# A second buffer for the output block ahead of its turn and for the gated product, with later turns

## The chip, the cores and the metric

The kernel runs on one core of a Trainium2 chip. The metric is the time of one execution on the device in microseconds. The kernel before took 4769.27 us (median of three runs, 4766.73 to 4771.13).

## What is computed

The reference is one two-layer network on `x` of shape (4, 1024, 1024). Layer 0 and layer 1 each begin with a bidirectional linear scan over the sequence (`_bi_wkv`); layer 0 then has one linear map, and layer 1 a mixture of experts with a shared branch:

```python
x = x + (wkv(x, side, side, w0, u0) @ (weight * scale).T + bias)          # layer 0
r = wkv(x, side, side, w1, u1)                                            # layer 1
flat = rmsnorm(r) * norm_w                                                # 4096 tokens, 1024 channels
top4, ids = softmax-top-4 of (flat @ router_w.T)                          # 32 experts
routed = sum over the 4 of weight * (silu(flat @ w1g) * (flat @ w1u)) @ w2
shared = (silu(flat @ sg) * (flat @ su)) @ sd
out = x + r + routed + shared
```

## The kernel before

The five engines run programs written out by hand, which wait for each other on semaphores. An engine executes its program in order: an instruction that waits holds back all that stand behind it on the same engine.

**Stages.** First come the scans of 8 of the 32 units alone, with the weights split into a high and a low part (0 to 302.60 us). Then the 4096 tokens are worked through in eight halves of 512 tokens (`h` = 0 to 7), beside the scans of the other units in halves 0 to 5. Then 149 tiles of 128 routed tokens go through the experts (from 2093.50 us).

**One half** has 32 steps. In step `i` TensorE (PE) computes one product: 24 matmuls of 128x512 into one PSUM bank (`product`, line 1573), of which a bank is reused after four products. In steps 0 to 15 the eight products of the linear map of half `h` (`STEP_L`) alternate with the eight products of the shared branch's last matrix of half `h - 1` (`STEP_D`: 3, 5, 7, 9, 12, 13, 14, 15). Steps 16 to 31 are the gate and up products of half `h`.

**The output blocks.** For each `STEP_D` product, block `o` = 0 to 7, VectorE (DVE) adds the residual one step later and writes `OV` (`down`, line 1364). PE turns `OV` by four transposes into `OUT_BANK` after the product of step `TURN_AT[o]` (`out_by_token`, line 1616); ScalarE (ACT) copies the bank in step `COPY_AT[o]` into one of two buffers `RS_OF` (`out_copy`, line 857); SyncE (SP) stores that buffer in step `COPY_AT[o] + 1` (`store_out`, line 502). `OV` is one buffer, so `down` of a block waits until the block before has been turned (`o_tr`). A turn waits until the copy of the block before has emptied `OUT_BANK` (`o_copy`).

**The gated product.** In steps 16 to 31 DVE multiplies the gate (line 1334) with the up product into the same `OV` (`gated_up`, line 1340); ACT takes the high part (`act_hi`, line 851), DVE the low part a step later (`split_act_lo`, line 1345), always ahead of the next `gated_up` in DVE's program.

**The squares.** PE sums the squares of the eight blocks of the half (`square_sums`, line 1589): block 6 in step 13, block 7 in step 14. In both steps a turn of the half before, if there is one, stands ahead of it. ACT makes the squares of blocks 6 and 7 in its step 13 (line 881). Its step 13 stands behind the store of the scan's gated result, which waits for DVE's line 1059.

**Between steps 15 and 16** the half is normalized. After the product of step 15, PE has one turn and then, for eight blocks in a row, a transposition and a product with the router's weights (`by_token`, lines 1600 and 1602). ACT's step 15 computes the root's logarithm and exponential (lines 889, 891); its step 16 begins with the output copy due then, if there is one, and goes on to the high parts of the eight normalized blocks (line 896) and the copies of the turned blocks (line 861). DVE's step 16 is: the root (lines 1369 to 1377), normalize blocks 0 and 1 (line 1386), low part of block 0 (line 1350, waits for ACT's line 896), `down` of output block 7, the next residual (line 1422), then normalize block 2, and so on. Product 16 needs the low parts. After product 16 PE transposes the logits (line 1609).

**After the last half** the last eight `STEP_D` products run alone (`tail`), interleaved with turns, copies and the split of the first expert's weights.

**GpSimd (POOL)** issues DMAs whose descriptors it writes itself into the scratch of `SCRATCH` bytes: the accumulations of the scans (line 644), 128 puts of routing entries (line 620; 112 in halves 6 and 7, 16 later), and for each expert tile a gather (line 600) and an accumulation into the output (line 610). Up to four turns of four puts may be under way (`PUTS`).

Of the kernel before, what the change touches and what calls it, by code (L numbers as in the profile page):

```python
# [8 lines left out]
P = 128  # L9
CB = CH // P  # L10
# [3 lines left out]
HALF = SEQ // 2  # L14
# [4 lines left out]
UNITS_PER_HALF = BLOCKS // HALVES  # L19
STEPS = FILLS_PER_UNIT * UNITS_PER_HALF  # L20
ALONE = 2 * UNITS_PER_HALF
SCRATCH = 4096

ROUTED_TILES = TOK * TOPK // P + EXPERTS
LIST_TILES = ROUTED_TILES + 2
# [12 lines left out]

STEP_L = (0, 1, 2, 4, 6, 8, 10, 11)
STEP_D = (3, 5, 7, 9, 12, 13, 14, 15)  # L40
TURN_AT = (5, 7, 9, 11, 13, 14, 15, 17)
COPY_AT = (6, 8, 10, 12, 14, 15, 17, 18)
SQUARE_AT = (3, 4, 5, 7, 9, 11, 13, 13)
SUM_AT = (5, 5, 6, 8, 10, 12, 13, 14)
FOLDED = 6
# [19 lines left out]
def turn_step(o):  # L65

    return TURN_AT[o]


def copy_step(o):  # L70
    return COPY_AT[o]

# [6 lines left out]
def store_step(o):  # L79
    return COPY_AT[o] + 1  # L80

# [17 lines left out]
def adaln_moe(nc, x_t, side_t, cond, w_all, u_all, lin_sb, norm_w, router_t, shared_w, expert_w, out):  # L99
    f32, f32r, bf16 = mybir.dt.float32, mybir.dt.float32r, mybir.dt.bfloat16  # L100
    i32, u32 = mybir.dt.int32, mybir.dt.uint32
    ALU, ACT, AX = mybir.AluOpType, mybir.ActivationFunctionType, mybir.AxisListType
# [9 lines left out]
    with ctx:  # L112
        def sb(name, cols, dt=f32):
            return ctx.enter_context(nc.sbuf_tensor(name, [P, cols], dt))
# [10 lines left out]
        chi, clo, zhi, zlo, ahi_s, alo_s = (halves[:, i * OP:(i + 1) * OP] for i in range(6))  # L125
# [24 lines left out]
        RES = work[:, SCAN:part0]  # L150
        neg_ident = RES[:, 0:P]
        Z0, Z1, SQ, RS, OV, R, SG, XL0, XL1, RL0, RL1 = (work[:, part0 + i * HALF:part0 + (i + 1) * HALF] for i in range(11))
        more = sb("more", 4 * HALF)
        RL2, RL3, RS1, SQ1 = (more[:, i * HALF:(i + 1) * HALF] for i in range(4))
        XL, RL, Z, T = [Z0, Z1, XL0, XL1], [RL0, RL1, RL2, RL3], [Z0, Z1], SQ
        RS_OF, SQ_OF = [RS, RS1], [SQ, SQ1]


        stage = work[:, 0:EW]
# [32 lines left out]
        ident = sb("ident", P)  # L192
# [14 lines left out]
        bank = lambda i: ps[i // 2][:, (i % 2) * 512:(i % 2) * 512 + 512]  # L207
        Z_BANK, OUT_BANK, SUM_BANK, LOGIT_BANK = (bank(i) for i in range(4, 8))
# [6 lines left out]
        s = {}  # L215
# [33 lines left out]
        def wait(eng, name, value):  # L249

            if not (isinstance(value, int) and value <= 0):
                eng.wait_ge(s[name], value)
# [39 lines left out]
        def summed(h, o):  # L292
            return (h + 1) * STEPS + ((o if final(h) else step_d(o)) - CB + 1)

        def scaled_gate(h, j):
            return h * STEPS + (CB + 2 * j + 1)
# [411 lines left out]
        def _(sc):  # L708
# [138 lines left out]
            def act_hi(h, j):  # L847
                sc.wait_ge(s["read_out"], scaled_gate(h, j) + 1)
                if j == 0:
                    wait(sc, "product", h * STEPS + CB)  # L850
                sc.activation(ahi_s[:, j * HALF:(j + 1) * HALF], OV, ACT.Copy).then_inc(s["a_hi_s"], 1)

            def out_copy(h, o):
                sc.wait_ge(s["o_tr"], h * CB + (o + 2))
# [9 lines left out]
            def fill(h, i, first, prev, next_):  # L864
                if prev and i == 0:
                    act_hi(h - 1, CB - 1)
                if not before_all(h):
# [38 lines left out]
                    for j in range(CB - 1):  # L906
                        if i == step_g(j) + 2:
                            act_hi(h, j)
# [19 lines left out]
            def tail():  # L928
                act_hi(HALVES - 1, CB - 1)
                sc.wait_ge(s["z_out"], 16 * HALVES)  # L930
                for o in range(CB):
                    if o == 4:
                        sc.wait_ge(s["product"], HALVES * STEPS - CB)
                    split_part_hi(0, o // 2, parts(o // 2)[o % 2])
                    if o:
                        out_copy(HALVES - 1, o - 1)
                    if o == CB - 1:
                        split_x(0, after=False)
                out_copy(HALVES - 1, CB - 1)
                sc.wait_ge(s["product"], HALVES * STEPS)  # L940
                for q in range(4, GROUPS):
                    split_part_hi(0, q, parts(q)[0])
# [75 lines left out]
        def _(ve):  # L1018
# [306 lines left out]
            def await_product(h, k):  # L1325
                ve.wait_ge(s["product"], h * STEPS + (k + 1))

            def gated_up(h, j):

                k = CB + 2 * j  # L1330
                ve.wait_ge(s["silu_sig"], h * CB + (j + 1))
                if j == 0:
                    ve.wait_ge(s["r_set"], h + 1)
                ve.tensor_tensor(T, bank(k % 4), SG, ALU.mult).then_inc(s["read_out"], 1)
                ve.wait_ge(s["read_out"], scaled_gate(h, j))
                await_product(h, k + 1)
                wait(ve, "a_lo_s", h * CB + j)
                if j == 0:
                    ve.wait_ge(s["o_tr"], h * CB + 1)
                ve.tensor_tensor(OV, bank((k + 1) % 4), T, ALU.mult).then_inc(s["read_out"], 1)  # L1340

            def split_act_lo(h, j):
                ve.wait_ge(s["a_hi_s"], h * CB + (j + 1))
                part = slice(j * HALF, (j + 1) * HALF)
                ve.tensor_tensor(alo_s[:, part], OV, ahi_s[:, part].bitcast(f32), ALU.subtract).then_inc(s["a_lo_s"], 1)

            def split_z_lo(h, o):
                ve.wait_ge(s["z_hi"], h * CB + (o + 1))
# [8 lines left out]
            def down(h, o, k, hk):  # L1357

                await_product(hk, k)
                if o == 0:  # L1360
                    ve.wait_ge(s["a_lo_s"], (h + 1) * CB)
                ve.wait_ge(s["o_tr"], h * CB + (o + 1))
                ve.wait_ge(s["res"], h * CB + (o + 1))
                ve.tensor_tensor(OV, bank(k % 4), RES[:, o * HALF:(o + 1) * HALF], ALU.add).then_inc(s["read_out"], 1)

            def root(h):

# [22 lines left out]
            def fill(h, i, first, prev, next_):  # L1390
# [3 lines left out]
                if prev and i == 0:  # L1394
                    gated_up(h - 1, CB - 1)
                if prev and i == 1:
                    split_act_lo(h - 1, CB - 1)
                if not before_all(h):
# [33 lines left out]
                    for j in range(CB - 1):  # L1432
                        if i == step_g(j) + 2:
                            gated_up(h, j)
                        if i == step_g(j) + 3:
                            split_act_lo(h, j)
# [13 lines left out]
            def tail():  # L1450
                gated_up(HALVES - 1, CB - 1)
                split_act_lo(HALVES - 1, CB - 1)
                for o in range(CB):
                    split_part_lo(0, o // 2, o % 2)
                    if o == CB - 1:
                        split_x(0)
                    down(HALVES - 1, o, o - CB, HALVES)
                for q in range(4, GROUPS):
                    split_part_lo(0, q, 0)
# [68 lines left out]
        def _(pe):  # L1528
# [16 lines left out]
            with pe.Fori(0, 2 * UNITS_PER_HALF) as u:  # L1545
                for m in range(4):
                    pe.wait_ge(s["split_hi"], u * 4 + (m + 1))
                    pe.wait_ge(s["split_lo"], u * 4 + (m + 1))
                    for j in range(2):
                        part = slice(j * HALF, (j + 1) * HALF)  # L1550
                        pe.matmul(ps[m % 2][:, part], ident[:, :], raw_w[m][:, part], start=True, stop=False)
                        last = pe.matmul(ps[m % 2][:, part], neg_ident,
                                         split_w[m][:, 2 * j * HALF:(2 * j + 1) * HALF].bitcast(f32), start=False, stop=True)
# [58 lines left out]
            def out_by_token(h, o):  # L1612
                pe.wait_ge(s["read_out"], summed(h, o))
                pe.wait_ge(s["o_copy"], h * CB + (o + 1))
                for t in range(HT):
                    last = pe.transpose(OUT_BANK[:, t * P:(t + 1) * P], OV[:, t * P:(t + 1) * P], ident[:, :])  # L1616
                last.then_inc(s["o_tr"], 1)

            def count_chosen(t0, t1, phase, before_each):
# [190 lines left out]
```

## Time and profile before

| | |
|---|---|
| runs | 4766.73, 4769.27, 4771.13 us |
| profiled execution | 4768.73 us; its span, first to last instruction, 4767.0 us |
| PE | 4449.3 us busy (93%) |
| DVE | 2546.6 us busy (53%) |
| ACT | 1796.5 us busy (38%) |
| POOL | 826.4 us busy (17%) |
| mean granted clock of TensorE | 0.968 |
| halves 1 to 5 | 498.47 to 1513.02 us |
| halves 6 and 7 | 1513.02 to 2040.46 us |
| last products, expert tiles | 2040.46 to 2093.50 us, and from there to the end |

A busy share is a mean over stages that have different limits, so the table only says where to look; the rows that the prediction rests on are in a section below. Matmuls are pipelined, so that PE is counted busy while it runs at a slower clock too.

### The profile page before, as it was taken

To read this page: it belongs to the slowest core of one execution; us is meant where nothing else is said; L and a number is where in the kernel's file an instruction comes from. 1 tells how busy PE (TensorE), PEld (TensorE's weight loads), DVE (VectorE), ACT (ScalarE), POOL (GpSimd) and SP (SyncE) were. 2 spreads that over 40 slices of the span, in tenths; PEclk is the share of its full clock that TensorE was granted. 3 is DMA by queue.
4 is the path that set the end of the run, shared out by engine and by line. 5 is a ranking of instruction groups with operands and counts; after the bars stand their busy time and mean duration, and the time that the engine had idled before them with its cause. 6 is when DMAs were issued, how large, how long until landed. Compare 5 with 4: busy or idle time off the path is not lost.

```text
span 4767.0 us, 60811 instructions
## 1 busy us (share of the span) xinstructions
PE 4449.3 (93%) x19790; PEld 3535.3 (74%) x19793; DVE 2546.6 (53%) x2723; ACT 1796.5 (38%) x2596; POOL 826.4 (17%) x1011
## 2 busy tenths in 40 slices
PE   6777999999999955999999999999999999999999
PEld 2245777877778734778888888888888888888887
DVE  8999999999998521433142342433432143333432
ACT  5665556555554311232132232433432143222331
POOL 1011201111111053101111111111211112111211
PEclk9898999999999977999999999999999999999999
DMA  6676878988878633564253453655644245444443
GB/s 228 253 267 208 291 262 264 306 277 282 270 251 309 220 104 115 193 247 129 60 164 92 131 166 95 203 152 155 205 123 111 58 145 185 107 114 113 143 130 62
DMA packets 253974, 857.06 MB, mean 180 GB/s; under 512 B 28832, under 2 KB 61728, under 8 KB 229024
## 3 DMA queue, kind: packets, MB, share of 16 engines
q1 hardware_dynamic: 172944, 572.77, 33.8%
q0 software_dynamic: 53776, 182.09, 17.8%
q10 hardware_dynamic: 27136, 100.67, 5.6%
q8 instruction: 68, 1.11, 0.1%
q14 instruction: 50, 0.41, 0.0%
HBM read 652.40 MB, written 181.01 MB: 175 GB/s over the span
## 4 chain that ended last, share of the span: by engine, by line
PE 54%; DMA 1%; issue 1%; DVE 1%; ACT 0%; POOL 0%; POOLq 0%; DVEq 0%; ACTq 0%
PE ps L1716 33%; PE ps L1730 16%; PE ps L1649 3%; PE ps L1705 1%; DMA work<-rows_dram,row_idx 1%; PE ps L1573 1%; DVE halves L1467 0%; ACT halves L948 0%; DMA out<-work,add_idx 0%; DVE work L1494 0%; PE ps L1616 0%; POOL acc L595 0%; POOL out L610 0%; POOLq L594 0%; DVE halves L1472 0%
## 5 line engine op out<-in xcount | busy, mean ns | idle before, releaser
L1716 PE MATMUL ps<-halves 128*128 128x512 f32 x7152 | 1696.7, 393 | 3.5 <-DVE halves L1472 2.7
L1573 PE MATMUL ps<-halves 128*128 128x512 f32 x6144 | 1460.0, 396 | 120.5 <-issue 110.1
L1716 PEld LDWEIGHTS ps<-halves 128*128 128x128 f32 x7152 | 1337.2, 189 | 279.0 <-DVE halves L1472 3.1
L1573 PEld LDWEIGHTS ps<-halves 128*128 128x128 f32 x6144 | 1162.4, 190 | 397.8 <-issue 154.9
L1730 PE MATMUL ps<-halves 128*128 128x512 f32 x3576 | 834.9, 389 | 1.3 <-DVE halves L1488 1.3
L1730 PEld LDWEIGHTS ps<-halves 128*128 128x128 f32 x3576 | 671.3, 188 | 140.8 <-DVE halves L1488 1.6
L1472 DVE TENSOR_TENSOR halves<-ps,halves 128x1024 fp32r<-128x1024 f32 x150 | 183.7, 1224 | 912.7 <-ACT halves L948 912.7
L610 POOL DMA_INDIRECT out<-work,add_idx x149 | 249.8, 1676 | 1414.0 <-DVE work L1494 1214.3
L1467 DVE TENSOR_TENSOR halves<-work,halves 128x1024 fp32r<-128x1024 f32 (+1 forms) x320 | 440.1, 1432 | 85.5 <-ACT halves L952 85.5
L948 ACT ACTIVATE halves<-ps 128x1024 fp32r<-128x1024 f32 x150 | 154.0, 1027 | 871.9 <-PE ps L1716 871.9
L952 ACT ACTIVATE halves<-work 128x1024 fp32r<-128x1024 f32 (+1 forms) x320 | 369.2, 1229 | 70.2 <-PE ps L1730 57.2
L1488 DVE TENSOR_TENSOR halves<-ps,halves 128x256 fp32r<-128x256 f32 x298 | 112.2, 418 | 491.8 <-ACT halves L980 491.8
L980 ACT ACTIVATE halves<-ps 128x256 fp32r<-128x256 f32 x298 | 98.4, 382 | 542.1 <-PE ps L1705 542.1
L1494 DVE TENSOR_SCALAR work<-ps,acc 128x512 f32<-128x512 f32 x149 | 111.5, 748 | 270.0 <-PE ps L1730 258.6
L986 ACT ACTIVATE work<-ps,acc 128x512 f32<-128x512 f32 x149 | 102.1, 685 | 401.9 <-PE ps L1730 380.5
L629 POOL TENSOR_SCALAR work<-work 128x1024 f32<-128x1024 f32 x33 | 105.3, 3190 | 701.0 <-DMA work<-side_t 698.7
L600 POOL DMA_INDIRECT work<-rows_dram,row_idx x151 | 152.0, 1006 | 123.2 <-POOL row_idx L596 69.7
L1649 PE MATMUL ps<-ident,work 128*128 128x128 f32 x1200 | 159.0, 277 | 13.3 <-DMA work<-rows_dram,row_idx 13.3
L620 POOL DMA_INDIRECT slots_dram<-acc x128 | 123.5, 965 | 239.3 <-DVE acc L1230 200.9
L1103 DVE TENSOR_TENSOR_SCAN work<-decay,edge_in,work 128x1024 f32<-128x1024 f32 x64 | 155.1, 2424 | 0.0
L1075 DVE TENSOR_TENSOR_SCAN work<-decay,work 128x1024 f32<-128x1024 f32 x64 | 151.3, 2365 | 1.4 <-DMA second<-work 1.4
L1086 DVE TENSOR_TENSOR_SCAN work<-decay,edge_in,work 128x1024 f32<-128x1024 f32 x64 | 149.6, 2337 | 3.1 <-ACT edge_in L747 3.1
(205 smaller groups left out, 3626.2 us busy)
## 6 DMA issues: line engine op xcount, KB each, us to landing
halves<-split_dram SPq DMA_DIRECT2D x512, 512.0 KB
work<-expert_w SPq DMA_DIRECT2D x192, 1024.0 KB, 4.8
split_dram<-halves ACTq DMA_DIRECT2D x32, 1024.0 KB, 4.9
plain<-shared_w SPq DMA_DIRECT2D x32, 512.0 KB, 3.3
gated_dram<-work ACTq DMA_DIRECT2D x32, 512.0 KB, 4.5
work<-side_t ACTq DMA_DIRECT2D x32, 512.0 KB, 5.8
work<-x_t ACTq DMA_DIRECT2D x32, 512.0 KB, 4.1
ratio_dram<-second ACTq DMA_DIRECT2D x32, 512.0 KB, 5.2
```

What stands on the lines that cost most here:

```text
L600: pool.indirect_dma_start(hx, None, rows_dram[:, :], bass.IndirectOffsetOnAxis(row_idx[:, :].bitcast(u32), 0)).then_inc(s["rows_in"], 16)
L610: pool.indirect_dma_start(out[:, :], bass.IndirectOffsetOnAxis(add_idx[:, :].bitcast(u32), 0), y, None, compute_op=ALU.add).then_inc(s["y_ ...
L948: sc.activation(xhi, ps_xt[:, :], ACT.Copy).then_inc(s["x_hi"], 1)
L952: sc.activation(whi[q][:, part], staged(q, part), ACT.Copy).then_inc(s["w1_hi" if q < 4 else "w2_hi"], 1)
L1075: ve.tensor_tensor_scan(G, d, EKV, 0.0, ALU.mult, ALU.add).then_inc(s["nf"], 1)
L1103: ve.tensor_tensor_scan(G[:, ::-1], d, G[:, ::-1], edge_in[:, 1:2], ALU.mult, ALU.add).then_inc(s["nb"], 1)
L1467: ve.tensor_tensor(wlo[q][:, part], staged(q, part), whi[q][:, part].bitcast(f32), ALU.subtract)\
L1472: ve.tensor_tensor(xlo, ps_xt[:, :], xhi.bitcast(f32), ALU.subtract).then_inc(s["x_lo"], 1)
L1573: last = pe.matmul(bank(k % 4), w, op[:, part], start=(c == 0 and w is w_hi and op is hi), stop=(c == CB - 1 and w is w_lo))
L1649: last = pe.transpose(ps_xt[:, c * P:(c + 1) * P], hx[:, c * P:(c + 1) * P], ident[:, :])
L1716: last = pe.matmul(ps_h[:, a * 512:a * 512 + 512], xp[:, xk * P:(xk + 1) * P], wp[:, rhs], start=(xk == 0 and xp is xhi and wp is whi[q]), ...
L1730: last = pe.matmul(ps_y[:, h * 512:h * 512 + 512], ap_[:, (q * 2 + k) * P:(q * 2 + k + 1) * P], wp[:, rhs:rhs + 512], start=(q == 0 and k ...
```

## The change

A buffer `more_ov` of 512 columns (2 KB in each partition) is added, and `OV_OF = [OV, more_ov]` is used in turn: block `o` of `down` and product `j` of `gated_up` use buffer `o % 2` or `j % 2`. The waits are loosened by one block: `down` waits for the turn of block `o - 2`, `gated_up` for the low part of `j - 2`; for `j` = 0 and 1 it waits for all turns of the half before. In `TURN_AT` blocks 4, 5 and 6 go from steps 13, 14, 15 to 14, 15, 16. In `COPY_AT` blocks 4 and 5 go from steps 14 and 15 to 15 and 16, and with them their stores, from SP's steps 15 and 16 to 16 and 17; the copy of block 6 stays in step 17 and that of block 7 in step 18. The steps of the squares and of their sums stay. The scratch for descriptors shrinks from 4096 to 2048 bytes.

```diff
-SCRATCH = 4096
+SCRATCH = 2048
...
-TURN_AT = (5, 7, 9, 11, 13, 14, 15, 17)
-COPY_AT = (6, 8, 10, 12, 14, 15, 17, 18)
+TURN_AT = (5, 7, 9, 11, 14, 15, 16, 17)
+COPY_AT = (6, 8, 10, 12, 15, 16, 17, 18)
...
+        OV_OF = [OV, sb("more_ov", HALF)[:, :]]
...
-                sc.activation(ahi_s[:, j * HALF:(j + 1) * HALF], OV, ACT.Copy).then_inc(s["a_hi_s"], 1)
+                sc.activation(ahi_s[:, j * HALF:(j + 1) * HALF], OV_OF[j % 2], ACT.Copy).then_inc(s["a_hi_s"], 1)
...
-                wait(ve, "a_lo_s", h * CB + j)
-                if j == 0:
+                if j >= 2:
+                    ve.wait_ge(s["a_lo_s"], h * CB + j - 1)
+                if j < 2:
                     ve.wait_ge(s["o_tr"], h * CB + 1)
-                ve.tensor_tensor(OV, bank((k + 1) % 4), T, ALU.mult).then_inc(s["read_out"], 1)
+                ve.tensor_tensor(OV_OF[j % 2], bank((k + 1) % 4), T, ALU.mult).then_inc(s["read_out"], 1)
...
-                ve.tensor_tensor(alo_s[:, part], OV, ahi_s[:, part].bitcast(f32), ALU.subtract).then_inc(s["a_lo_s"], 1)
+                ve.tensor_tensor(alo_s[:, part], OV_OF[j % 2], ahi_s[:, part].bitcast(f32), ALU.subtract).then_inc(s["a_lo_s"], 1)
...
-                ve.wait_ge(s["o_tr"], h * CB + (o + 1))
+                wait(ve, "o_tr", h * CB + o)
...
-                ve.tensor_tensor(OV, bank(k % 4), RES[:, o * HALF:(o + 1) * HALF], ALU.add).then_inc(s["read_out"], 1)
+                ve.tensor_tensor(OV_OF[o % 2], bank(k % 4), RES[:, o * HALF:(o + 1) * HALF], ALU.add).then_inc(s["read_out"], 1)
...
-                    last = pe.transpose(OUT_BANK[:, t * P:(t + 1) * P], OV[:, t * P:(t + 1) * P], ident[:, :])
+                    last = pe.transpose(OUT_BANK[:, t * P:(t + 1) * P], OV_OF[o % 2][:, t * P:(t + 1) * P], ident[:, :])
```

## Rows read from the trace of the kernel before

**Rows 1.** Windows, by stage: busy us and instructions by engine, PEclk, DMA share, GB/s

```profile
498.47:1513.02 1014.55, 983.63 (x4292) 772.71 (x4290) 955.26 (x829) 578.74 (x812) 149.06 (x80) 0.99 0.83 277
1513.02:1707.38 194.36, 194.22 (x861) 153.52 (x862) 118.19 (x178) 64.36 (x105) 17.75 (x17) 1.00 0.70 236
1707.38:2040.46 333.08, 223.37 (x875) 163.19 (x874) 72.72 (x150) 57.53 (x92) 116.43 (x123) 0.78 0.41 132
...
2093.50:4767.00 2673.50, 2646.28 (x12516) 2210.52 (x12516) 925.17 (x1206) 786.80 (x1207) 479.02 (x745) 0.99 0.46 132
```

**Rows 2.** Waits of PE: line, whom it waited for, us in total, times, longest

```profile
PE ps L1573 <- issue: 110.1, 54, 4.3
...
PE ps L1616 <- DVE work L1364: 17.6, 6, 3.8
```

**Rows 3.** Line 1364, DVE idle before it until: us, times

```profile
  PE ps L1616: 43.6, 10
```

**Rows 4.** Timeline, step 13 of half 2: start, us, engine line [idle before <-releaser]

```profile
784.64 1.23 DVE L1059 TENSOR_TENSOR work<-work 128x1024 f32<-128x1024 f32 x1
...
786.52 0.66 PE L1616 MATMUL ps<-ident,work 128*128 128x128 f32 x4 [2.03 <-DVE work L1364]
786.83 0.63 ACT L881 ACTIVATE work<-plain 128x512 f32<-128x512 f32 x1 [2.99 <-DVE work L1059]
...
787.52 1.12 PE L1589 MATMUL ps<-work,ones 128*128 128x512 f32 x2 [0.34 <-ACT work L881]
```

**Rows 5.** Timeline of PE, the product of step 14 in halves 2 and 4

```profile
788.08 6.05 PE L1573 MATMUL ps<-halves 128*128 128x512 f32 x24
...
1192.64 7.49 PE L1573 MATMUL ps<-halves 128*128 128x512 f32 x24
```

**Rows 6.** Windows over step 14 of halves 2 and 4, columns as in rows 1

```profile
787.50:794.40 6.90, 6.88 (x30) 5.37 (x31) 6.86 (x7) 4.34 (x5) 2.80 (x1) 1.00 0.85 292
1191.90:1200.40 8.50, 8.50 (x30) 6.25 (x31) 8.43 (x8) 4.29 (x5) 4.28 (x2) 0.80 0.73 270
```

**Rows 7.** Timeline, half 6, from the end of step 14 into the normalization

```profile
1599.39 0.60 ACT L857 ACTIVATE more<-ps 128x512 f32<-128x512 f32 x1 [6.17 <-PE ps L1616]
...
1604.74 1.29 ACT L896 ACTIVATE halves<-work 128x512 fp32r<-128x512 f32 x2 [3.13 <-DVE work L1386]
...
1605.40 0.69 DVE L1350 TENSOR_TENSOR halves<-work,halves 128x512 fp32r<-128x512 f32 x1
1605.51 0.60 PE L1616 MATMUL ps<-ident,work 128*128 128x128 f32 x4
...
1606.20 0.69 DVE L1364 TENSOR_TENSOR work<-ps,work 128x512 f32<-128x512 f32 x1
...
1606.93 0.75 DVE L1422 SCALAR_TENSOR_TENSOR work<-work,lsb,plain 128x512 f32<-128x512 f32 x1
...
1607.63 0.75 DVE L1386 SCALAR_TENSOR_TENSOR work<-plain,nrm,work 128x512 f32<-128x512 f32 x1
...
1609.01 0.66 PE L1600 MATMUL ps<-ident,work 128*128 128x128 f32 x4
```

**Rows 8.** Timeline, half 2, turn ahead of the normalization and third transposition in it

```profile
800.74 0.60 PE L1616 MATMUL ps<-ident,work 128*128 128x128 f32 x4
...
804.74 0.66 PE L1600 MATMUL ps<-ident,work 128*128 128x128 f32 x4 [0.25 <-DVE work L1386]
```

**Rows 9.** Timeline, half 6, a turn between two products

```profile
1629.91 0.60 PE L1616 MATMUL ps<-ident,work 128*128 128x128 f32 x4
...
1630.27 2.08 PE L1573 MATMUL ps<-halves 128*128 128x512 f32 x8
```

**Rows 10.** Timeline, the last turn of all

```profile
2092.11 0.66 PE L1616 MATMUL ps<-ident,work 128*128 128x128 f32 x4 [3.46 <-DVE work L1364]
```

**Rows 11.** Line 502, the stores of the output blocks

```profile
DMA to landing us min/median/max: 2.3/6.0/11.6
```

**Rows 12.** Waits of POOL ahead of the puts of line 620

```profile
POOL slots_dram L620 <- issue: 38.4, 126, 0.3
```

## Prediction

> **What bounds the kernel now.** I read the windows by stage first: the change acts in halves 1 to 7, so I want to know which engine is late there. In halves 1 to 5 both large engines are nearly full, PE with 983.6 and DVE with 955.3 of 1014.6 us; in half 6 PE is busy 194.2 of 194.4 us and DVE only 118.2; the expert tiles, more than half of the span, are PE's and hold none of the edited lines [rows 1]. So a wait of DVE taken away in halves 6 and 7 buys nothing unless PE was waiting too. Second, PE's waits: the turns waited 17.6 us in six places for `down` [rows 2]; that is what the change is aimed at. Third, the other side: DVE stood 43.6 us in ten places until a turn freed `OV` [rows 3], nearly all of it where PE is full. Fourth, the timeline where these waits stand, and what is late right behind each.
>
> **Part 1, the wait of turn 4 in step 13.** Five of the six waits are here, one in each of halves 1 to 5 (2.0 to 3.8 us, 14.1 us together); the sixth is the last turn of all, 3.46 us [rows 10]. In half 2 the turn of block 4 starts at 786.52 after 2.03 us, released by DVE's `down`. The reader should look one row further: the sum of squares, next in PE's program, waits another 0.34 us for ACT's square, which starts at 786.83 because ACT stood behind DVE's line 1059 [rows 4]. The change moves the turn out of step 13, the sum stays. The sum then starts when the square is done, 787.52 as before, and so does product 14. The stall changes its name from `down` to the square and keeps its end: gain 0, bounds 0 and 14.1 us (if nothing held the sum). The turn itself was free there, because it ran inside this wait.
>
> **Part 2, PE colder in halves 2 and 3.** In half 2 PE now is idle from the end of product 13 to the sum: 2.03 + 0.66 + 0.34 = 3.0 us without the turn in between [rows 4]. In half 4 a wait of about that length (turn and 0.34 us included) was followed by a granted clock of 0.80 on the mean of step 14, that is a stretch at the lower level (1.2 GHz), against 1.00 in half 2; product 14 took 7.49 us there and 6.05 in half 2 [rows 5, 6]. I take the dip also for halves 2 and 3, which escaped it: 2 x (7.49 - 6.05) = 2.9 us. Bounds: 0, and 5 x 1.44 = 7.2 us.
>
> **Part 3, the turn that leaves step 13 for step 16.** Steps 14 and 15 keep one turn each (4 and 5 for 5 and 6), step 13 loses one, step 16 gains turn 6. A turn between two products delays the second by 1630.27 - 1629.91 = 0.36 us [rows 9]. In halves 6 and 7 PE is full in both steps and the sum is zero. In halves 1 to 5 step 13 gave it for nothing and PE runs product upon product after step 16, so 5 x 0.36 = 1.8 us. Bounds 0 and 7 x 0.36 = 2.5.
>
> **Part 4, the copy of block 5 at the head of ACT's step 16.** Each instruction of a moved step counts, and this one lands in front of something that is waited for. In half 6 the turn ahead of the normalization starts at 1605.51; ACT made the high part of block 0 already at 1604.74, during product 15 [rows 7]. Now that turn is block 5's, its copy is due in ACT's step 16, ahead of line 896, and ACT waits for the turn as it did in step 15 (1599.39, released by the turn) [rows 7]. From the start of the turn: turn 0.60, copy 0.60, high part 0.64 (line 896 took 1.29 for two), then on DVE low part 0.69, `down` to residual 0.73, residual to normalize 0.70, normalize block 2 0.75: 4.71 us; neighbours in the rows overlap by some hundredths, so 4.65 [rows 7]. PE's third transposition needs block 2. It began 1609.01 - 1605.51 = 3.50 us after the turn, with PE unbroken; now 4.65, that is 1.15 us late. Rows 7 stand for halves 1, 4, 5, 6 and 7 (3.50 or 3.51 us); in halves 2 and 3 DVE was late already and it began after 4.00 us [rows 8], so 0.65. From there PE sets the pace in both versions, so nothing is caught up: 5 x 1.15 + 2 x 0.65 = 7.05 us. Bounds: 0 if ACT's delay is hidden, and 13.8 if the whole shift of the high part passes on, 7 x (1605.51 + 0.60 + 0.60 - 1604.74).
>
> **Part 5, what costs nothing.** The gated product: the low part of `j - 1` stands ahead of product `j` in DVE's own program, so the wait taken away had long been met; its cover is that order. The earlier `down` in halves 6 and 7: PE is full [rows 1], what is late next is the product itself. The last products: `down` of blocks 1 to 6 comes earlier, but the last one stands in DVE's program behind the split of the first expert's tokens, which needs the copy after the last but one turn; the 3.46 us stay [rows 10]. The copy of block 4, in ACT's step 15 for 14, meets the turn of step 14 just where the copy of block 5 did. The stores of blocks 4 and 5 come one step later on SP, behind the loads of that step's weights and, for block 5, directly ahead of block 6's store and the 2 MB store of the rows; the copy of block 7 needs block 5's buffer back, one product (6.05) and one turn (0.60) after that store is now issued [rows 5, 7], and a store landed after 6.0 us on the median, 11.6 at most [rows 11]. At most 11.6 - 6.65 = 5.0 us of ACT's wait in a half, usually none: 0, bounds 0 and 5.0.
>
> **Part 6, the scratch.** The puts followed each other with gaps that were never over 0.3 us [rows 12], and with 112 in a row; no put waited for room at 4096 bytes. I take 0 at 2048. In a sentence for itself: the Trainium skill (DMA: Bandwidth & Descriptors, sections Terms and The descriptor swizzle) gives a descriptor 16 bytes and a 128-partition transfer nine of them for each engine and direction, by which, as an estimate, 2048 bytes hold 14 such DMAs in flight where this kernel allows 16 puts; a ring that fills would make the sum 0 to the price of the fourth rival. No run here shows how full the ring gets.
>
> **The sum**: 0 + 2.9 + 1.8 + 7.05 = 11.75 us on the profiled execution's 4768.73 gives 4780.5; the median stands 0.54 above it, so **4781 us**, 0.25% slower. A measurement of this kernel can tell about 0.2%, 9.5 us, from no change.
>
> **The rivals.** First, **the change works as drawn** (faster): the waits of turn 4 really go. Place: step 13 of halves 1 to 5; price 14.1 us, 4755; it decides if ACT's square can start before `down` is done. Against it: the 2.99 us that ACT waits for line 1059, and the 0.34 us that the sum waits after the turn [rows 4]. Second, **halves 1 to 5 swallow it** (no change): DVE is busy 94% there [rows 1], and if DVE alone sets their length, the late normalization falls into PE's own waits. Then only halves 6 and 7 pay, 2 x 1.15 = 2.3: 4771.6. Against it: DVE itself stands in that chain (its low part waits for ACT), so it is late by the same time. That the second buffer for the gated product does nothing is part of this case. Third, **the store of block 5 is late** and ACT's step 18 holds the gated product: in three of seven halves up to 3 x 5.0 = 15 us more, 4785 to 4796. Fourth, **POOL waits for the smaller ring**. In half 7 PE crept for long stretches with no releaser shown (110.1 us in 54 gaps) [rows 2], which is why half 7 takes 333 us and half 6 takes 194 [rows 1]; POOL's 116.4 us in half 7, most of it puts, run beside it. If each of the 28 early turns of four puts had to wait one landing, up to 6.0 us [rows 11], PE would creep up to 28 x 6.0 = 168 us longer: 4781 to 4950. Against it: the gaps of 0.3 [rows 12].
>
> **How the numbers follow.** My sum: 0.57, of 4774 to 4790, three quarters of it over the bound. The first rival 0.13, the second 0.21, the third 0.04, the fourth 0.05. Slower by over 0.2%: 0.43 + 0.04 + 0.05 = 0.52; within: 0.14 + 0.21 = 0.35; faster: 0.13. The range leaves out the first and the fourth rival (0.18). Its low end takes the second rival's 4771.6 with half of the stall of step 13 saved, 4764; its high end takes the upper bounds of parts 2, 3 and 4 together, 7.2 + 2.5 + 13.8 = 23.5, 4793. The likeliest case alone is 4774 to 4790.
>
> **What would show it.** In the profile after: ACT's line 896 starts in each of halves 1 to 7 behind a copy (857) that waited for the turn, and the third transposition comes 4.65 us after that turn; the sum of squares in step 13 waits for line 881 about 3 us in halves 1 to 5, and PE's waits of line 1616 for line 1364 shrink from 17.6 to 3.5; DVE's 43.6 us of line 1364 on turns vanish and PE stays as full in half 6; the puts keep gaps of 0.3. I am wrong if product 14 starts earlier against DVE's line 1059 than it did, if the distance stays at 3.5 us, or if half 7 changes by more than two microseconds.

## The result and the profile after

The changed kernel takes 4777.93 us (median; the kernel before 4766.21 on the same chips): 1.0023 of the time before, interval 1.0018 to 1.0029. It is slower by 11.7 us. The span of the profiled execution is 4778.6 us against 4767.0, 11.6 us more, so the two traces differ by as much as the medians. All lines of the code stand one or two further down: the product is line 1575 (1573 before), the turn 1618, the sum of squares 1591, the transposition of a normalized block 1602, `down` 1366, DVE's low part 1352 and normalize 1388, ACT's square 882, copy 858 and high part 897.

First the windows by stage (columns as in rows 1): halves 1 to 5, half 6, half 7, and all that follows.

```profile
499.30:1525.10 1025.80, 986.55 (x4292) 775.50 (x4291) 953.83 (x829) 578.00 (x812) 148.79 (x81) 0.98 0.83 274
1525.10:1720.50 195.40, 194.26 (x861) 153.54 (x862) 118.17 (x178) 64.15 (x105) 17.73 (x17) 1.00 0.69 235
1720.50:2052.40 331.90, 220.20 (x876) 161.55 (x875) 72.51 (x150) 57.20 (x92) 116.34 (x123) 0.79 0.41 133
2052.40:4778.60 2726.20, 2694.48 (x12749) 2250.11 (x12747) 942.81 (x1225) 801.02 (x1225) 481.55 (x748) 0.99 0.47 134
```

Halves 1 to 5 took 1014.55 us [rows 1] and take 1025.80: 11.25 us of the 11.6. Half 6 is longer by 1.04 (194.36 before), half 7 shorter by 1.2 (333.08 before). Of DVE's busy time nothing was added (955.26 before, 953.83 after); what grew is the time in which it stands. The rest of the difference lies ahead of half 1, which begins 0.8 us later.

Second, PE's waits (line, whom it waited for, us in total, times, longest), which answer rows 2:

```profile
PE ps L1575 <- issue: 110.5, 51, 4.3
...
PE ps L1591 <- ACT work L882: 31.4, 6, 11.7
...
PE ps L1618 <- DVE more_ov L1366: 3.5, 1, 3.5
...
PE ps L1618 <- DVE work L1366: 0.7, 1, 0.7
```

The waits of the turn for `down` are gone but for the last turn of all and one of 0.7 us: the change does what it says. In their place stands the sum of squares, 31.4 us. In the kernel before its line was:

```profile
PE ps L1589 <- ACT work L881: 13.1, 5, 11.7
```

The wait of 11.7 us lies in half 0 and is in both kernels. The other four were 0.34 us each; now they are five, one in step 13 of each of halves 1 to 5, 3.2 to 4.8 us long and 19.7 us in all.

Third, DVE's side: what it waited for ahead of line 1366 (us, times), against rows 3, and the one wait of DVE that is new:

```profile
  PE ps L1575: 51.2, 13
  PE ps L1618: 13.1, 4
...
DVE halves L1352 <- ACT halves L897: 13.2, 7, 1.9
```

The 43.6 us on turns have become 13.1, but `down` now waits 51.2 us for the product itself, for which the kernel before has this line:

```profile
  PE ps L1573: 24.0, 5
```

In all it is 64.3 us for 67.6 before. The buffer let DVE come sooner to a place where there was nothing yet to do. The low part, line 1352, waits 1.9 us in each of seven halves for ACT's high part.

Fourth, the places. The timeline of step 13 in half 2, against rows 4:

```profile
788.48 1.23 DVE L1060 TENSOR_TENSOR work<-work 128x1024 f32<-128x1024 f32 x1
...
790.68 0.63 ACT L882 ACTIVATE work<-plain 128x512 f32<-128x512 f32 x1 [2.99 <-DVE work L1060]
...
791.36 2.07 PE L1591 MATMUL ps<-work,ones 128*128 128x512 f32 x2 [4.77 <-ACT work L882]
...
792.44 1.41 PE L1575 MATMUL ps<-halves 128*128 128x512 f32 x1
```

The same two links as in rows 4: ACT stands behind DVE's line 1060 (1059 before) for 2.99 us, and PE behind ACT. No turn breaks the wait any more, and it is 4.77 us in one piece. It ends where it ended: the sum starts 2.88 us after the start of DVE's line in both kernels. The sum itself then takes 2.07 us where it took 1.12, and the window over step 14 that follows it (columns as in rows 1; rows 6 had a granted clock of 1.00 there) shows the clock:

```profile
792.30:801.50 9.20, 9.20 (x31) 6.89 (x30) 7.75 (x8) 3.48 (x4) 4.26 (x2) 0.71 0.58 189
```

PE is busy for all of the 9.20 us at a mean granted clock of 0.71, that is for a part of it at the lower level of 1.2 GHz. This step took 6.78 us before and takes 9.19.

And the normalization of half 6, against rows 7:

```profile
1617.12 0.60 PE L1618 MATMUL ps<-ident,more_ov 128*128 128x128 f32 x4
...
1617.76 0.60 ACT L858 ACTIVATE more<-ps 128x512 f32<-128x512 f32 x1 [4.54 <-PE ps L1618]
...
1618.25 1.14 ACT L897 ACTIVATE halves<-work 128x512 fp32r<-128x512 f32 x2
1618.90 0.69 DVE L1352 TENSOR_TENSOR halves<-work,halves 128x512 fp32r<-128x512 f32 x1 [1.93 <-ACT halves L897]
...
1619.51 0.68 DVE L1366 TENSOR_TENSOR more_ov<-ps,work 128x512 f32<-128x512 f32 x1
...
1620.23 0.75 DVE L1424 SCALAR_TENSOR_TENSOR work<-work,lsb,plain 128x512 f32<-128x512 f32 x1
1620.90 0.75 DVE L1388 SCALAR_TENSOR_TENSOR work<-plain,nrm,work 128x512 f32<-128x512 f32 x1
...
1621.70 0.66 PE L1602 MATMUL ps<-ident,work 128*128 128x128 f32 x4 [1.01 <-DVE work L1388]
```

ACT stood 4.54 us at the copy of block 5, in front of the high part, and from the turn (1617.12) to the third transposition (1621.70) it is now 4.58 us; it was 3.50. PE waits 1.01 us for it. All seven halves show 4.58.

A table of the steps, worked out from the start of each product to the start of the next in the traces (us; steps 13 to 16 added over halves 1 to 5), holds all kernels that follow. "Same order" are the eight kernels whose turns and copies in these steps stand as before (before itself, e1, e5 to e9, e12): their scatter tells what one profile is worth. Halves 1 to 5 as a whole took 1011.0 to 1016.2 us in these eight, 1025.8 after the change, 1018.4 in e2, and 1021.7 in e3 and in e4.

| kernel | step 13 | step 14 | step 15 | step 16 | 13 to 16 | half 6 | half 7 |
|---|---|---|---|---|---|---|---|
| before | 53.4 | 36.8 | 94.8 | 29.7 | 214.8 | 194.4 | 333.1 |
| same order, lowest to highest | 51.5 to 55.2 | 36.8 to 40.3 | 93.8 to 94.8 | 29.7 | 214.8 to 218.0 | 194.4 | 325.9 to 333.1 (without e7 to e9, e12) |
| after | 54.5 | 42.6 | 99.1 | 31.9 | 228.1 | 195.5 | 331.9 |
| e2, copy behind | 54.9 | 40.5 | 93.7 | 31.9 | 221.0 | 194.4 | 332.0 |
| e3, square early | 31.7 | 33.9 | 130.5 | 31.9 | 228.1 | 195.5 | 333.3 |
| e4, both | 31.7 | 33.9 | 127.6 | 31.9 | 225.1 | 194.4 | 331.2 |
| e10, light before | 35.0 | 33.9 | 93.7 | 29.7 | 192.3 | 194.4 | 326.4 |
| e11, light after | 33.0 | 33.9 | 99.1 | 31.9 | 197.9 | 195.5 | 329.1 |

### The profile page after: what moved, and what is told of

It reads as the page before. It is cut to its first block, busy times and chain, and to the rows that moved or that the text cites. A ratio compares the mean times of both kernels' runs of the same rounds, so it can differ in the third digit from the quotient of the medians.

```text
span 4778.6 us, 60803 instructions
## 1 busy us (share of the span) xinstructions
PE 4453.6 (93%) x19790; PEld 3538.5 (74%) x19793; DVE 2545.0 (53%) x2723; ACT 1795.2 (38%) x2596; POOL 826.5 (17%) x1011
## 3 DMA queue, kind: packets, MB, share of 16 engines
q8 instruction: 68, 1.11, 0.1%
## 4 chain that ended last, share of the span: by engine, by line
PE 75%; DVE 8%; issue 6%; DMA 2%; ACT 0%; POOL 0%; ACTq 0%; DVEq 0%; POOLq 0%
PE ps L1718 33%; PE ps L1575 19%; PE ps L1732 16%; PE ps L1651 3%; PE ps L1604 1%; PE ps L1707 1%; DVE work L1087 1%; DMA work<-rows_dram,row_idx 1%; DVE work L1078 1%; PE ps L1602 1%; DVE work L1076 1%; DVE work L1104 1%; DMA second<-work 1%; DMA work<-side_t 0%; DVE work L1100 0%
## 5 line engine op out<-in xcount | busy, mean ns | idle before, releaser
L1651 PE MATMUL ps<-ident,work 128*128 128x128 f32 x1200 | 159.0, 277 | 12.6 <-DMA work<-rows_dram,row_idx 12.6
```

The costliest lines, as they stand in the source:

```text
L1651: last = pe.transpose(ps_xt[:, c * P:(c + 1) * P], hx[:, c * P:(c + 1) * P], ident[:, :])
```

## The experiments

**The buffers alone.** The changed kernel with the old order of turns and copies:

```
-TURN_AT = (5, 7, 9, 11, 14, 15, 16, 17)
-COPY_AT = (6, 8, 10, 12, 15, 16, 17, 18)
+TURN_AT = (5, 7, 9, 11, 13, 14, 15, 17)
+COPY_AT = (6, 8, 10, 12, 14, 15, 17, 18)
```

> The change's two buffers and its 2048 bytes of scratch, with the turns and copies of blocks 4 to 6 in the steps of the kernel before. My theory (the whole loss comes from the moved turns and copies, the buffers and the scratch are worth nothing): ratio to before 1.000, within 0.9995 to 1.0005; step 15 takes 18.75 us (19.25 in halves 2 and 3) and the third transposition comes 3.5 to 4.0 us after its turn, as before; turn 4 still ends a wait of step 13, because its down comes as late as product 13 lets it. Rival (the 2 KB scratch makes POOL wait): half 7 is longer by several us, ratio 1.001 or more, and the puts show gaps over 0.3 us. Rival (the buffers free DVE in halves 1 to 5): ratio 0.997 to 0.999.

Measured: 4766.98 us, ratio 0.9998 (0.9989 to 1.0007). The wait of the turn for `down` is back, by PE's waits of this kernel:

```profile
PE ps L1618 <- DVE work L1366: 15.6, 5, 3.8
```

Two buffers for `OV` and the scratch of 2048 bytes are worth nothing, neither way, that this interval shows, and steps 15 and 16 take what they took before. The loss lies in the two lines of step numbers.

**The copy of block 5 out of the head of ACT's step 16.**

```
-                        if prev and i == copy_step(o):
+                        if prev and i == copy_step(o) and i != 2 * CB:
 ...
+                        if prev:
+                            out_copy(h - 1, 5)
```

> The change whole, but ACT makes the copy of block 5 in step 16 behind its other work, not at the head of the step. My theory: the high part of the normalized block 0 starts during product 15 again, the third transposition comes 3.5 us after the turn (4.0 in halves 2 and 3), step 15 is back at 18.75 and 19.25 us; the kernel is 6 to 7 us faster than the change, ratio to before about 1.001. Rival (DVE alone sets the length of halves 1 to 5, the normalization there falls into PE's own waits): halves 1 to 5 keep their lengths, only halves 6 and 7 gain 1.07 each, 2 us in all, ratio 1.002.

Measured: 4771.32 us, ratio 1.0011 (1.0002 to 1.0020), 5.7 us better than the change by the two ratios, whose intervals just overlap (the change's begins at 1.0018). What decides is the place. In the timeline of half 6 the high part starts in product 15 again, and the third transposition follows its turn at the old distance (product 1577, turn 1620, transposition 1604, normalize 1390 in this kernel):

```profile
1608.78 1.29 ACT L897 ACTIVATE halves<-work 128x512 fp32r<-128x512 f32 x2 [3.13 <-DVE work L1390]
...
1609.54 0.60 PE L1620 MATMUL ps<-ident,more_ov 128*128 128x128 f32 x4
...
1613.05 0.66 PE L1604 MATMUL ps<-ident,work 128*128 128x128 f32 x4
```

From 1609.54 to 1613.05 it is 3.51 us. Step 15 falls by 5.4 us in halves 1 to 5 and by 1.08 in each of halves 6 and 7, and halves 1 to 5 as a whole are 7.4 us shorter. That speaks against the rival, that DVE's fullness swallows this delay in halves 1 to 5; the time alone, with its interval up to 1.0020, doesn't exclude it.

**The square of block 6 a step earlier**, so that the sum of squares in step 13 needs not wait for it:

```
-SQUARE_AT = (3, 4, 5, 7, 9, 11, 13, 13)
+SQUARE_AT = (3, 4, 5, 7, 9, 11, 12, 13)
```

> The change whole, but ACT's square of block 6 stands in step 12, not step 13, so that the sum of squares in step 13 no longer waits for it. My theory (in the change the stall of step 13 only changed its name, and it costs PE's clock on top): step 13 falls to about 6.4 us in halves 1 to 5, step 14 to about 6.8 us with no stretch at half clock; since DVE is nearly full in these halves, only part of the 14 to 17 us so won stays, 5 to 8 us against the change, ratio to before 1.0007 to 1.0013. Rival (the stall is DVE's lateness, which no order of PE can give back): the waits of step 13 appear in another step at the same length, ratio to before 1.0023 as with the change.

Measured: 4775.45 us, ratio 1.0012 (1.0003 to 1.0021). Step 13 falls to 6.34 us in every half and step 14 to 6.78, as my theory has it, and step 15 grows from 19.8 to 26 us: 228.1 us over the four steps, to the tenth what the change takes, though in other steps. PE's waits of this kernel show the new place, a transposition that waits for the normalized block (line 1388):

```profile
PE ps L1602 <- DVE work L1388: 38.2, 8, 10.4
```

In the place the rival won: the wait is DVE's lateness, and PE's order only chooses where to stand for it. The ratio, though, lies in the range of my theory, some 5 us below that of the change; in the profile 4.1 us of it lie in halves 1 to 5 outside these four steps. The two intervals overlap, and whether those 5 us are real stays open.

**Both edits together.**

> The change with both of the other edits: copy of block 5 behind ACT's other work of step 16, and the square of block 6 in step 12. My theory: the two losses are separate and add up, 11 to 15 us against the change, 4764 us plus or minus 3, ratio to before 0.999 to 1.000. Rival (one loss hides the other): no more than the better of the two single edits.

Measured: 4776.90 us, ratio 1.0014 (1.0005 to 1.0023): not 12 us better than the change, and no better than the copy's edit alone (1.0011), from which the intervals don't separate it. The timeline of half 3 shows the normalization's beginning:

```profile
1014.33 1.11 PE L1604 MATMUL ps<-ident,work 128*128 128x128 f32 x4 [5.79 <-DVE work L1390]
1015.37 1.92 PE L1606 MATMUL ps<-work,rw 128*32 128x512 f32 x2
```

PE stands 5.79 us in one piece for DVE, and its next instructions take 1.11 and 1.92 us where their kind takes 0.60 to 0.66 and 1.05 in half 6 of the changed kernel. My theory fell: with the wait at the head of the normalization the earlier high part wins nothing in halves 1 to 5 as a whole (1021.7 us with and without it), only half 6 keeps its 1.08 us.

**The same square in the kernel before**, where turn 4 still stands in step 13 (the edit as above):

> The kernel before, with one edit: ACT's square of block 6 in step 12, not step 13. Turn 4 still stands in step 13 and waits for down there. My theory (two waits lie one on the other in step 13, and taking one alone buys only what it exceeds the other by): the waits of the turns for down stay at 14 us in halves 1 to 5, the 0.34 us behind them goes, at most 1.7 us faster, ratio 0.9996 to 1.000. Rival (the square alone was the bound): ratio 0.997 to 0.998.

Measured: 4760.87 us, ratio 0.9997 (0.9988 to 1.0007). By PE's waits of this kernel the turns wait as before (17.6):

```profile
PE ps L1616 <- DVE work L1364: 18.0, 6, 3.8
```

Two waits lie one on the other in step 13, and taking away one alone was worth nothing: the square's here, the turn's in the change.

**A lighter DVE, before and after.** In both kernels, one edit, which leaves the Newton refinement of the reciprocal out of 896 of 1024 columns:

```
-ve.scalar_tensor_tensor(F, F, low[:, at], N, ALU.add, ALU.mult).then_inc(s["newton1"], 1)
+ve.scalar_tensor_tensor(F[:, 0:128], F[:, 0:128], low[:, at], N[:, 0:128], ALU.add, ALU.mult).then_inc(s["newton1"], 1)
 ...
-ve.scalar_tensor_tensor(N, F, 2.0, N, ALU.subtract, ALU.mult).then_inc(s["newton2"], 1)
+ve.scalar_tensor_tensor(N[:, 0:128], F[:, 0:128], 2.0, N[:, 0:128], ALU.subtract, ALU.mult).then_inc(s["newton2"], 1)
```

> The kernel before, with DVE made lighter: the two Newton instructions of each line work on 128 of their columns, so the reciprocal is left unrefined in the rest and the output differs by a little. Theory (DVE sets the length of halves 1 to 5): these five halves come down to PE's own time, 194.4 us each like half 6, 970 to 980 in all against 1011 to 1015; the waits of the turns in step 13 vanish. Rival (the waits come from the order of PE's and ACT's work): halves 1 to 5 lose less than 10 us in all, step 13 still waits.

> The changed kernel with the same lighter DVE (Newton instructions on 128 columns). Theory (the change's loss is 1.08 us a half from the late normalization and the turn in step 16, everything else comes from DVE being nearly full): each of halves 1 to 6 takes 195.4 us, that is 1.1 us more than the light kernel before; the whole is 7 to 8 us slower than the light kernel before, with no wait in step 13 and step 14 at 6.8 us. Rival (the loss in steps 13 and 14 belongs to the order itself): steps 13 and 14 are still some 5 us longer in all than in the light kernel before, 12 us in the whole.

Measured: 4581.88 us for the light kernel before, 4591.41 for the light changed one (four runs each): 9.5 us between them, where the theory had 7 to 8 and its rival 12. The choice of experts hangs on the values left unrefined, so what follows half 7 is not that of the other kernels, and against those I compare halves only. The windows over halves 1 to 5, first the light kernel before, then the light changed kernel:

```profile
480.30:1457.10 976.80, 969.28 (x4291) 766.10 (x4290) 880.99 (x829) 580.85 (x815) 141.62 (x79) 1.00 0.86 288
```

```profile
479.80:1466.30 986.50, 972.77 (x4292) 768.43 (x4291) 878.98 (x830) 579.21 (x815) 138.61 (x79) 1.00 0.85 285
```

With 74 us less of DVE the five halves lose 38 us, PE is full, the granted clock is 1.00, and step 13 takes 6.8 us in four of the five halves, as in half 6. PE's two waits there are all but gone, in the light kernel before:

```profile
PE ps L1589 <- ACT work L881: 0.3, 1, 0.3
PE ps L1616 <- DVE work L1364: 0.3, 1, 0.3
```

and in the light changed kernel:

```profile
PE ps L1591 <- ACT work L882: 0.6, 2, 0.4
```

DVE is what PE waits for there. The change still costs, and in these four steps its own price stands alone. Steps 13 to 16 are 5.6 us longer: 5.4 in step 15 (1.07 a half), 2.2 in step 16 (0.44 a half), less 2.0 in step 13. Step 14 costs nothing. Halves 1 to 5 as a whole differ by 9.7, the rest of it in the last and first steps of a half (31 and 0), by amounts that differ from half to half, in step 31 of both signs; two profiles don't settle that part, and my 195.4 us a half, met in half 6, was missed by 0.8 to 3.1 in halves 1 to 5.

**The scratch, smaller still.** The kernel before with 1024 bytes in place of 4096 (`SCRATCH = 1024`):

> The kernel before with a descriptor scratch of 1024 bytes in place of 4096. My theory (no put waits for room in the ring): ratio 1.000 within 0.0007, the early puts of half 7 keep gaps of 0.3 us or less. Rival (POOL waits for room once the ring is small): gaps of some microseconds between the puts, half 7 longer by 3 us or more for each group of four.

Measured: 4760.58 us, ratio 0.9994 (0.9984 to 1.0004). POOL's waits ahead of the early puts, first in the changed kernel, then with 1024 bytes:

```profile
POOL slots_dram L621 <- issue: 81.1, 112, 47.2
```

```profile
POOL slots_dram L620 <- issue: 81.2, 112, 47.3
```

The one long gap stands ahead of the first put. The kernel before has it too, and there its releaser shows, DVE:

```profile
POOL slots_dram L620 <- DVE acc L1230: 47.2, 1, 47.2
```

The other 111 come to 33.9 us, 0.3 each, as in rows 12. No put is seen to wait for room. The estimate that the prediction made from the Trainium skill (DMA: Bandwidth & Descriptors, sections Terms and The descriptor swizzle), 14 DMAs in 2048 bytes, would be 7 in 1024; with either size the gaps stay at 0.3 us, and how many puts were under way at once no run here shows.

**The creep of half 7.** The prediction met it as the background of the fourth rival: in half 7 PE has 110 us of gaps with no releaser while POOL issues puts. The kernel before, with each group of four early puts paced by one of PE's own products, from the ninth of half 7:

```
 for t in range(EARLY):
+    pool.wait_ge(s["product"], (HALVES - 1) * STEPS + t)
     put_entries(t)
```

> The kernel before, but POOL issues each group of four early puts in half 7 only after one more product of that half is done, so that the 112 puts are spread over 28 products in place of running in one piece of 141 us. Theory (PE creeps in half 7, 110 us in 54 gaps with no releaser shown, because its instructions come late as long as puts are issued without a pause): half 7 falls from 333 us towards 200, the kernel is 50 to 110 us faster, ratio 0.977 to 0.99. Rival (each put costs PE its part wherever it stands): half 7 stays at 333 us within 10, ratio 1.000. Rival (the puts are needed early): what follows half 7 starts late, ratio over 1.002.

Measured: 4659.07 us, ratio 0.9783 (0.9767 to 0.9799). Half 7 falls from 333.1 to 200.1 us. Some 26 us are given back behind it: the puts end at 1939.7 us, 29 us into the next stage, and PE's waits of this kernel show a gather that comes late (12.6 us in four waits after the change):

```profile
PE ps L1650 <- DMA work<-rows_dram,row_idx: 33.6, 5, 20.3
```

The same with the count eight products lower (`- ALONE`):

> The kernel before with the early puts paced by half 7's products, one group of four behind each product, but beginning with the half's first product, not with its ninth as in the first paced version (there the puts ran from 1758 to 1940 us, and a gather of tokens waited 20.3 us after it). Theory (a group of four puts behind each product costs PE nothing, and only the puts' end matters to what follows): half 7 stays at 200 us, the puts end some 50 us earlier, the wait of 20.3 us goes; about 4635 us, ratio 0.972 to 0.975. Rival (that wait has another cause): 4659 us, ratio 0.978 as the first paced version. Rival (PE creeps at any puts ahead of the ninth product): half 7 well over 210 us.

Measured: 4651.42 us, ratio 0.9763 (0.9747 to 0.9780). The wait of 20.3 us is gone, but half 7 takes 210.2, not 200, and the time is 16 us over the 4635 that I expected: the last 16 puts, which the pacing leaves in one piece, now fall into half 7, at 1893 to 1913 us, and PE has 7.0 us of gaps without a releaser in six places at 1908 to 1917 us (the 9.2 us in nine places that the last run's expectation names are those of the whole trace).

The same in bursts, 16 puts behind every fourth product:

> As the version before it, but 16 puts in one go after every fourth product: some 20 us of puts, then a pause of some 4 us. Theory (PE creeps where puts run on without a pause, and it takes some tens of us of them until it begins; any pause lets PE's instructions through): half 7 within 215 us, few or none of PE's gaps without a releaser. Rival (what counts is the share of time in which puts are issued, five sixths here): half 7 creeps much as before, 280 us or more.

Measured: half 7 takes 250.7 us (one run, 4688.96). Both numbers missed: with bursts of some 20 us PE still creeps, though for 50 us in all, not 130. Against the first paced version, product by product, 27 us are lost beside the first six bursts, which have pauses of 5 to 14 us between them, and 24 us beside the last 32 puts, which ran in one piece (1892 to 1933 us) because the last 16 are not paced. So pauses between bursts of 16 don't prevent the creep, and the share of time in puts alone doesn't tell it either.

At last all 128 puts paced, beginning two products earlier than in the second paced version; the line stands in both loops, of the early puts and of the last 16:

```
+    pool.wait_ge(s["product"], (HALVES - 1) * STEPS - ALONE - 2 + t)
```

> As the paced version that begins with half 7's first product, but all 128 puts are paced, the last 16 too, and the first group stands two products earlier. Theory (what is left of PE's gaps there, 9.2 us in nine places at 1908 to 1917 us, lies beside the 16 puts that still run in one piece): half 7 falls from 210 to 200 us, about 4641 us, ratio 0.974. Rival (PE's gaps there come from something else at the end of half 7): 4651 us, ratio 0.976. Rival (the later end of the puts now holds the first gather): the waits for gathered tokens grow past 12.5 us and eat the gain.

Measured: 4640.85 us, ratio 0.9744 (0.9727 to 0.9760), 124 us faster than the kernel before. The windows over half 7, first of the version with bursts, then of this one:

```profile
1709.40:1960.20 250.80, 217.06 (x876) 163.87 (x875) 72.65 (x150) 57.64 (x92) 129.20 (x132) 0.90 0.53 175
```

```profile
1709.20:1910.90 201.70, 200.18 (x875) 155.64 (x874) 72.77 (x150) 57.46 (x92) 120.06 (x122) 1.00 0.65 210
```

## Why the prediction was right

Its sum was 11.75 us on the profiled execution; measured are 11.6, and 11.7 on the medians. The stated 4781 us stands 3 us above the measured 4777.93, because the median of the kernel before was 4766.21 on these chips and not 4769.27. The direction, the size and the main place (halves 1 to 5, nothing after half 7) are those of the likeliest case.

That the sum is met to 0.2 us is luck. Steps 13 to 16 grew by 13.3 us in halves 1 to 5 and by 2.2 in halves 6 and 7 together, 15.5 in all, and the rest of the kernel gave 3.9 back, in stretches where profiles of one order of work differ by more: see the table for half 7 and for halves 1 to 5 as a whole. Point by point:

- **Part 1, gain 0: right.** Step 13 takes 54.5 us in five halves after, 53.4 before, inside the scatter of the same order. The prediction read that from one row further on, the 0.34 us that the sum waited after the turn [rows 4]. Its sign of being wrong did not come: product 14 of half 2 starts 3.96 us after the start of DVE's line 1060, where it was 3.44, so not earlier. The lighter DVE shows what the row could only suggest: the link behind both waits is DVE. The sum's wait was put at about 3 us and is 3.9 on the mean of the five halves.
- **Part 2, the clock: right in direction, the size not settled.** Foreseen were 2.9 us in halves 2 and 3; those two rose by 2.4 and 2.1, half 1 by 0.9, half 5 by 0.6, half 4 fell by 0.3, 5.7 in all. But the profile of before is the lowest of eight with that order: against their mean of 38.9 it is 3.7, and the second experiment, whose step 13 is that of the change, stands 1.6 above that mean, hardly over the highest of the eight (40.5 against 40.3). A term that hangs on whether the clock falls after a wait was priced on one profile, and one profile was not enough.
- **Part 3, the turn in step 16: right, 1.8 against 2.2** in halves 1 to 5 (0.44 a half, not 0.36). In halves 6 and 7 step 13 gives back 0.45 and step 16 takes 0.43: the zero that was foreseen.
- **Part 4, the copy at the head of step 16: right.** 4.58 us from turn to third transposition against 4.65 foreseen; 1.07 a half in halves 1, 4, 5, 6 and 7 and 0.57 in 2 and 3, 6.5 us against 7.05. With this one copy moved, in the second experiment, step 15 gives it back.
- **Parts 5 and 6, nothing: right.** The last turn waits 3.5 us as before [rows 10], what follows half 7 takes 2726.2 us against 2726.5, no copy waited for a late store, the puts keep their gaps. Only DVE's 43.6 us on turns did not vanish: 13.1 stayed. And half 7 was no sign to go by: it changed by 1.2 us, while four kernels with the old order and unpaced puts lie 7 us apart there.

The first rival (works as drawn) failed on the square, and the third experiment shows that it would have failed without the square as well: the wait would have gone to the normalization. The second (halves 1 to 5 swallow the delay) failed as argued: DVE itself waits 1.9 us in that chain in each half, and with the lighter DVE step 15 costs 1.07 a half all the same. Two of my later theories were wrong: that an earlier square frees step 13 to PE's gain, and that the two losses add up. Both took the last link of a wait for its cause.

## What to carry to other kernels

A wait that is removed is only worth what the next wait on the same engine leaves of it: read the row behind it. If the engine that both hang on is nearly full, as DVE is here with 955 of 1015 us, look for work to take off that engine: none of the orders tried here gave the wait back, 74 us less of DVE's work did. A step that is moved takes all its instructions with it, and one that lands in front of something that is waited for, here a copy of 0.6 us, can cost more than the move wins: 6.5 us here, for waits of 14 us of which nothing came back. And gaps without a releaser are worth an experiment of one line: here pacing the puts took 133 us out of half 7, eleven times what the change moved.

## What the runs showed of the hardware

PE creeps while POOL issues indirect puts without a pause. In the changed kernel the early puts run from 1709 to 1850 us; PE's gaps without a releaser begin some 20 us after the first put and end 14 us after the last one, and the matmuls come one by one:

```profile
1739.57 0.59 PE L1575 MATMUL ps<-halves 128*128 128x512 f32 x1 [1.53 <-issue]
1742.36 0.59 PE L1575 MATMUL ps<-halves 128*128 128x512 f32 x1 [2.20 <-issue]
1745.16 0.59 PE L1575 MATMUL ps<-halves 128*128 128x512 f32 x1 [2.21 <-issue]
```

The DMA queues between 1710 and 1860 us (packets, MB, share of 16 engines) show what else changes. In the kernel before, with 101 puts in that stretch:

```profile
q14 instruction: 3, 0.02, 0.0%
```

and with all puts paced, 92 of them in it:

```profile
q8 instruction: 5, 0.08, 0.2%
q14 instruction: 5, 0.04, 0.1%
```

The packets of the queue q8 that carry instructions, 16 KB each, come every 27 us or so elsewhere in halves 6 and 7, and not once in those 150 us. They are there again when a group of four puts stands behind each product. With 16 in a row q8 has its five packets and half 7 is still 50 us longer than 200.

The missing packets need not be a cause. In half 6 of the kernel before PE has 117 to 129 matmuls and 127 to 137 weight loads from one packet of q8 to the next. From the last one ahead of the pause to the next, 1708 to 1869 us, it has 141 and 150, and with all puts paced, where half 7 takes 201.7 us, the first stretch of half 7 has 150 and 159. So the packets come with PE's progress, as if they were its own instructions, and a PE that creeps would need fewer. The paced versions show that the puts in one piece bring the creep; which resource they hold, and whose instructions q8 carries, no run here shows.
